# A graph network layer: ten of the gathered edge tiles fetched row by row by SyncE instead of by GpSimd's indirect DMA

### What does this kernel compute?

```python
def reference(x, src, dst, W1a, W1b, ln1_g, ln1_b, w, ln2_g, ln2_b, W2a, W2b):   # x: 12500 x 128 fp32
    h = relu(layernorm(x))                          # 212500 edges (src, dst), sorted by dst, self loops included
    msg = relu(h[src] @ W1a.T) @ W1b.T
    sums = segment_sum(msg, dst, num_segments=12500)
    cnt = segment_sum(ones, dst, num_segments=12500)
    agg = layer_norm(sums / maximum(cnt, 1.0), ln1_g, ln1_b)
    fx = layer_norm(h + (h - agg) * w, ln2_g, ln2_b)
    return x + relu(concatenate([fx, agg], axis=1) @ W2a.T) @ W2b.T
```

### What does the change do?

Ten edge tiles, the last of the fourth chunk in periods 5, 8, ..., 32, are no longer fetched by GpSimd. SyncE loads each of their 1280 row numbers from `idx` on chip into a register and issues a DMA of one row of 512 bytes from the table. The rows land in the first ten slots of `x_src`, which are free once their own rows have been normalised (`e_hs`). The first 128 rows are issued before the store of node tile 0, the others 15 at a time behind the store of each node tile and the load that follows it. TensorE waits for all rows of a tile (`rows_in`) and takes it from `x_src`. On ScalarE a wait is added in the branch of the program that isn't taken for this input.

```diff
--- before.py
+++ after.py
@@ -38,6 +38,9 @@
 
 CAT = tuple(sum(CHS[:c]) for c in range(NCH))
 HALF = CAT[NCH // 2]
+
+BYROW = 10
+ROWS = 15
 WIDTH = 704
 ROW = 386
 
@@ -101,6 +104,14 @@
         g, last = divmod(s - NPRE, NCH // 2)
         return g if last == NCH // 2 - 1 and k == chunk_tiles(s) - 1 and 0 <= g < NRAW else None
 
+
+    def row_of(s, k):
+        r, c = divmod(s - NPRE, NCH)
+        i, off = divmod(r - 5, 3)
+        return i if c == 3 and k == chunk_tiles(s) - 1 and off == 0 and 0 <= i < BYROW and s < NM else None
+
+    row_tiles = [PRE + (5 + 3 * i) * PER + DN + CAT[3] + CHS[3] - 1 for i in range(BYROW)]
+
     def raw_tile(g):
         return PRE + g // 2 * PER + DN + (TICKS if g % 2 else HALF) - 1
 
@@ -108,7 +119,7 @@
     fills, filled = {}, {}
     for s in range(NS):
         for k in range(chunk_tiles(s)):
-            if raw_of(s, k) is None:
+            if raw_of(s, k) is None and row_of(s, k) is None:
                 fills[s % 4, k] = fills.get((s % 4, k), 0) + 1
                 filled[s, k] = fills[s % 4, k]
 
@@ -366,6 +377,7 @@
         sums_set = sem("sums_set")
         xn_in = [sem(f"xn_in{i}") for i in range(4)]
         first_in, x_src_in = sem("first_in"), sem("x_src_in")
+        rows_in = [sem(f"rows_in{i}") for i in range(3)]
         e_var, e_std, e_rstd, e_norm, e_hs, e_turned, e_copied, e_made, e_msg = (
             sem(n) for n in ("e_var", "e_std", "e_rstd", "e_norm", "e_hs", "e_turned", "e_copied", "e_made", "e_msg"))
         u_h, u_hw, u_mixed, u_shift, u_shift2, w_spread = (
@@ -461,11 +473,23 @@
                 sp.wait_ge(u_res, t + 1)
                 sp.dma_start(out[ds(t * P, rows), :], res[q][0:rows, :]).then_inc(res_out[q], 16)
 
+
+            def fetch_row(n):
+                i, e = divmod(n, P)
+                if e == 0:
+                    sp.wait_ge(e_hs, i + 1)
+                    if i >= 3:
+                        sp.wait_ge(rows_in[i % 3], 16 * P * (i // 3))
+                row = sp.value_load(idx[e:e + 1, row_tiles[i]:row_tiles[i] + 1], min_val=0, max_val=N - 1)
+                sp.dma_start(x_src[e:e + 1, i, :], table[ds(row, 1), :]).then_inc(rows_in[i % 3], 16)
+
             sp.wait_ge(flag_set, 1)
             flag = sp.value_load(flag_i[0:1, 0:1], min_val=0, max_val=1)
             with sp.If(flag == 0):
                 load_tile(0, 0)
                 load_tile(1, 1)
+                for n in range(P):
+                    fetch_row(n)
                 late = next(t for t in range(NT) if lane[t] > 1)
                 for t in range(NT):
                     if start[t] + 22 > start[late] and (t == 0 or start[t - 1] + 22 <= start[late]):
@@ -477,6 +501,8 @@
                     for i in range(t + 1, NT):
                         if before[i] == t:
                             load_tile(i, lane[i], last=i == NT - 1)
+                    for n in range(P + ROWS * t, min(P + ROWS * (t + 1), P * BYROW)):
+                        fetch_row(n)
                 for q in range(4):
                     sp.wait_ge(res_out[q], 16 * lane.count(q))
             with sp.Else():
@@ -673,12 +699,17 @@
                 nc.tensor.matmul(psC[s % 2], ones[:, :], hot_sum[:, s % 4, :], start=True, stop=True)
 
             def add_tile(s, k):
+                rows = gat[:, s % 4, k * D:(k + 1) * D]
                 if raw_of(s, k) is not None:
                     pe.wait_ge(e_msg, raw_of(s, k) + 1)
+                elif row_of(s, k) is not None:
+                    i = row_of(s, k)
+                    pe.wait_ge(rows_in[i % 3], 16 * P * (i // 3 + 1))
+                    rows = x_src[:, i, :]
                 else:
                     pe.wait_ge(got[s % 4][k], 16 * filled[s, k])
                 n = chunk_tiles(s)
-                last = nc.tensor.matmul(psS[s % 2], gat[:, s % 4, k * D:(k + 1) * D], hot[:, s % 4, k, :],
+                last = nc.tensor.matmul(psS[s % 2], rows, hot[:, s % 4, k, :],
                                         start=k == 0, stop=k == n - 1)
                 if k == n - 1:
                     last.then_inc(chunk_used, 1)
@@ -991,6 +1022,7 @@
                         act.wait_ge(c_low, NB)
             with act.Else():
                 act.wait_ge(g_sum, ET)
+                act.wait_ge(sums_set, 1)
 
                 def one_node(t, q, n):
                     for f in (take_sums, std_sum, scale_sum, node_h, scale_agg, std_mix, scale_mix, scale_fx, relu_hidden):
```

### What does the profiler show before the change?

The page is one execution under the profiler, slowest core; times in us unless marked ns, Lnnn a source line. Parts: engine busy times, 40 slices in busy tenths (PEclk is TensorE's granted clock), DMA queues, the critical chain, the costliest instruction groups (busy, mean ns, idle before and its releaser), DMA issues.

```text
span 1550.6 us, 35594 instructions
## 1 busy us (share of the span) xinstructions
PE 1403.8 (91%) x9509; PEld 1064.4 (69%) x9509; DVE 1216.6 (78%) x4759; ACT 1070.5 (69%) x2625; POOL 1165.2 (75%) x1195
## 2 busy tenths in 40 slices
PE   3643899999999999999999999999999999999987
PEld 3632677777777677677767777677767777677655
DVE  5879788888888888788878888788878888787743
ACT  3926777777777777677767777777767777677623
POOL 7768777777777777777777777777777777777774
PEclk7965799999999999999999999999999999999995
DMA  8831122222222222222222222222222222222221
GB/s 215 221 92 43 45 56 67 63 62 61 62 64 60 63 64 63 60 64 64 62 60 63 63 62 64 56 64 64 63 59 65 62 64 63 60 64 62 62 66 40
DMA packets 97866, 107.64 MB, mean 69 GB/s; under 512 B 24710, under 2 KB 78714, under 8 KB 97674
## 3 DMA queue, kind: packets, MB, share of 16 engines
q0 software_dynamic: 37920, 77.74, 19.5%
q1 hardware_dynamic: 59754, 27.67, 6.4%
HBM read 92.50 MB, written 12.82 MB: 68 GB/s over the span
## 4 chain that ended last, share of the span: by engine, by line
POOL 57%; issue 19%; PE 13%; DVE 8%; ACT 1%; DMA 1%; DVEq 1%; SPq 0%; ACTq 0%; POOLq 0%
POOL gh L528 57%; PE ps L703 5%; PE ps L692 2%; PE ps L681 2%; PE ps L599 1%; DVE blocks L1165 1%; DVE ones_hot L1217 1%; DVE mem L1204 1%; DVE mem L1200 1%; ACT blocks L866 1%; PE ps L590 0%; DVE st L1136 0%; DVE hot_sum L1230 0%; DMA gh<-in_src_dram 0%; DVE gh L1224 0%
## 5 line engine op out<-in xcount | busy, mean ns | idle before, releaser
L528 POOL DMA_INDIRECT gh<-messages,idx x1121 | 1101.5, 983 | 346.1 <-issue 340.4
L866 ACT CAST blocks<-ps 128x396 f32 (+1 forms) x1428 | 720.7, 505 | 309.2 <-PE ps L692 215.3
L703 PE MATMUL ps<-mem,blocks 128*128 128x385 bf16 x3332 | 720.1, 327 | 0.0
L681 PEld LDWEIGHTS ps<-gh 128*128 128x128 f32 x2370 | 410.3, 196 | 116.5 <-DMA gh<-messages,idx 66.4
L692 PE MATMUL ps<-ones_hot 128*128 128x396 bf16 (+1 forms) x1428 | 439.3, 333 | 37.9 <-ACT blocks L866 20.3
L681 PE MATMUL ps<-gh 128*128 128x64 f32 x2370 | 427.0, 264 | 29.4 <-DMA gh<-messages,idx 26.8
L1217 DVE TENSOR_SCALAR ones_hot<-iota_r,key 128x396 bf16<-128x396 f16 (+1 forms) x1428 | 445.7, 331 | 0.8 <-issue 0.4
L703 PEld LDWEIGHTS ps<-mem,blocks 128*128 128x128 bf16 x3332 | 325.0, 98 | 166.7 <-issue 0.5
L692 PEld LDWEIGHTS ps<-ones_hot 128*128 128x128 bf16 x1428 | 161.1, 114 | 78.6 <-issue 35.5
L1230 DVE TENSOR_REDUCE hot_sum<-gh 128x64 f32<-128x384 f32 x215 | 160.0, 744 | 0.2
L1238 DVE TENSOR_TENSOR nodes<-nodes,ps 128x128 f32 x215 | 61.7, 287 | 104.7 <-PE ps L681 68.2
(11 more groups left out here) (199 smaller groups left out, 1566.5 us busy)
## 6 DMA issues: line engine op xcount, KB each, us to landing
gh<-messages,idx POOLq DMA_INDIRECT x1121, 3.0
nodes<-in_x_dram SPq DMA_DIRECT2D x95, 64.0 KB
out_dram<-nodes SPq DMA_DIRECT2D x95, 64.0 KB
mem<-in_x_dram SPq DMA_DIRECT2D x13, 448.0 KB
messages<-mem SPq DMA_DIRECT2D x12, 448.0 KB, 3.5
messages<-blocks SPq DMA_DIRECT2D x2, 448.0 KB, 3.0
mem<-in_x_dram,idx POOLq DMA_INDIRECT x54
gh<-in_src_dram SPq DMA_DIRECT2D x1, 768.0 KB
```

The source lines that it names most:

```text
L528: return nc.gpsimd.indirect_dma_start(out=gat[:, s % 4, k * D:(k + 1) * D], out_offset=None, in_=table, in_offset=bass.IndirectOffsetOnAxi ...
L681: last = nc.tensor.matmul(psS[s % 2], gat[:, s % 4, k * D:(k + 1) * D], hot[:, s % 4, k, :], start=k == 0, stop=k == n - 1)
L703: last = nc.tensor.matmul(psD, A[:, hi, 0:DCOL], parts[:, hi, 0:3 * D + 1], start=hi == 0, stop=hi == NT - 1)
L866: nc.scalar.copy(A[:, hi0:hi1, ds(at, DWIN)], psA[b % 2][:, 0:n].rearrange("p (i c) -> p i c", c=DWIN)).then_inc(taken, 1)
```

### What were the times without the change?

| | |
|---|---|
| time before, median of 3 runs | 1549.63 us (1546.68 to 1550.77) |
| the profiled execution, its own time | 1552.69 us |
| its span | 1550.6 us |
| PE busy | 1403.8 us (91%) |
| DVE busy | 1216.6 us (78%) |
| POOL busy | 1165.2 us (75%) |
| ACT busy | 1070.5 us (69%) |
| granted TensorE clock, mean | 0.953 |
| chain of waits, by engine | POOL 57%, issue 19%, PE 13%, DVE 8% |
| DMA traffic | 107.64 MB, mean 69 GB/s |

### What was predicted before the run?

SyncE was to become the bound: rows begin at 172.7 us, 128 take 131 us, 77 tiles at 16.1 us take 1240 us, to about 1544 us; plus 236 us gives 1780 us, range 1580 to 2000 us.

### Did it help?

The kernel now needs 35.7% more time.

The kernel after the change takes 2101.48 us (median of 4 runs, 2098.97 to 2101.87); the kernel before took 1548.2 us beside it. The ratio is 1.3568 (95% interval 1.3544 to 1.3593): 553 us slower. The prediction had the direction and the bound right, but expected 232 us and not 553.

A forecast was written before the change was run, and what follows sets the result against it.

The forecast's parts named there:

- GpSimd bounds the kernel before: Where the change acts, GpSimd issues one gathered tile after another, some 1.25 us per tile, with TensorE having room to follow.
- ten gathers less: On GpSimd, the change saves 10 x 1.25 = 12.5 us, at best an end near 1537 us.
- SyncE becomes the bound: In SyncE's in-order queue, a node tile with 15 rows needs 16.1 us, against one every 14.0 us before.
- the weight of a row's time: Over SyncE's 1280 single-row fetches, each 0.05 us of a row is worth 64 us of kernel time.
- the size of a row: On SyncE, one fetched row costs 0.90 to 1.10 us, about 1.02 us with the small moves between.
- the rest of a node tile's turn: On SyncE, a node tile's store and load take 0.8 us besides its 15 rows.
- The stretch behind the last row: After the rows end at about 1544 us, 256 us less about 20 us regained: 236 us to the end.
- the register load: Per row on SyncE, loading the row number: 0.276 us on ScalarE, 0.473 us in SyncE's one sample.
- the DMA issue: Per row on SyncE, 0.344 us for a whole tile and hardly less for a row.
- the range check and the assertion: Per row on SyncE, range arithmetic of 0.174 us and its assertion of 0.029 us.
- the residual add: It waits for the load for tile t+2, queued behind the rows on SyncE; then VectorE and TensorE stop.
- the many small DMAs: Rival in the experiments: the row DMAs' traffic, landing or TensorE's wait for 128 of them is the trouble; no chance given.

### Why the change made it slower, and where the prediction failed

The main cause, outright: SyncE needs 1.25 us for a fetched row (register load 0.50, range check 0.147, assertion 0.018, address 0.042 and 0.029, DMA issue 0.271, and 0.25 between the six). With 15 rows, a store and a load it needs 20.0 us for a node tile, where a node tile had been finished every 14.0 us. From 340 to 1874 us SyncE waited for another engine only once, for 0.3 us. The loads of later node tiles stand in that queue, ScalarE's normalisation waits 488.1 us for them, TensorE and VectorE wait behind it, and GpSimd waits 611.0 us for buffers. With all the row DMAs kept but their addresses constant, so that register load, check and address arithmetic were gone, the kernel took 1540.5 us instead of 2101.5.

Right: that GpSimd bounds the kernel before, at 1.25 us for a gather, and that ten gathers less are worth at most 12.5 us. With the constant addresses, which cut SyncE's time per row to 0.30 us, the kernel was 11 us faster than before (ratio 0.9933, 0.9914 to 0.9952).

Right: that SyncE becomes the bound, through the node tiles' loads behind the rows, until the buffers that GpSimd fills ahead run out. The chain of waits turned from 57% GpSimd to 63% SyncE.

Right: the weight of a row's time. The forecast counted 128 rows and 77 tiles of 15, so 1283 us of kernel for each us of a row. With five loads put ahead of five DMAs a row took 0.215 us less and the kernel 273 us (1268 for one us); with the range check left out, 0.279 us and 352 us (1262). Each of these two was run once; both differences are far above the 3 us within which the four runs of the change agree.

Wrong, and the step that failed: the size of a row, forecast as 1.02 us, was 1.25 us. The forecast summed the durations of a row's instructions to 0.90 to 1.10 us, and that sum was good, since the six medians add up to 1.00 us. It left out the time between them, 0.03 to 0.05 us behind each of six, 0.25 us in all; only 0.02 us or so was added, for small moves. In the trace of before such time could be seen, behind a DMA issue. SyncE's timeline of the kernel before has it at the store of a node tile and the load behind it:

```profile
325.56 0.34 SPq L462 DMA_DIRECT2D out_dram<-nodes  x1
325.95 0.43 SPq L457 DMA_DIRECT2D nodes<-in_x_dram  x1
```

The store ends at 325.90 us and the load starts 0.05 us later, though SyncE waits for nothing there. The missed 0.23 us a row are 0.23 x 1283 = 295 us.

A smaller part of the same term: the rest of a node tile's turn was forecast as 0.8 us, the durations of a store and a load. It is 20.03 - 15 x 1.25 = 1.28 us. Store and load with what lies behind them take 0.88 of it; the rest are pauses of about 0.35 us that SyncE makes once in some twenty rows, 61 of them over the run. 77 tiles make that 0.48 x 77 = 37 us. Together the two make 332 us. In the trace the rows run from 172.8 to 1874.1 us, 1701 us where 131 us for the first 128 rows and 1240 us for the 77 tiles were forecast, 330 us more. The stretch behind the last row, forecast as 236 us, took 2101.5 - 1874.1 = 227 us, 9 us less. 330 - 9 = 321 us, which is what 2101.5 exceeds 1780 by.

Within the 1.00 us the parts were not as forecast either: the register load was put between 0.276 us (ScalarE's) and 0.473 us (SyncE's only sample), and was 0.497 us, some 0.12 us above the middle, while the DMA issue was put at 0.344 us and was 0.271 us, and the range check and the assertion were 0.04 us shorter than forecast. These misses nearly cancel, so the good sum was partly luck.

A detail that was wrong: the late load was expected to be waited for by the residual add. The trace has ScalarE's normalisation of the same rows wait for it, earlier in the node tile, so there is less slack. This shows in a run in which SyncE keeps up in the steady part but not at the start: with the register loads and their range checks kept and the row DMAs left out, the 128 loads at the start moved the first store from 224.0 to 242.7 us, ScalarE waited 13.5 us once, and the kernel was 7 us slower than before (ratio 1.0047, 1.003 to 1.0064) for all that GpSimd ran ahead.

Ruled out: that the many small DMAs are the trouble. All 1280 stayed in the kernel with the constant addresses, which took 1540.5 us, and GpSimd's gathers took 972 ns in the changed kernel against 983 ns before.

Left open: why a register load takes 0.50 us in the loop over rows and 0.27 us elsewhere. Moving loads away from a DMA issue made them fast, but with the row DMAs left out most loads right behind a DMA issue were fast too (median 0.278 us), so the issue ahead is not the whole cause.

### What carries over to other kernels?

A sequencer with nothing to do is not free capacity: price each small instruction by its start-to-start time in the trace, gaps included, multiply it by the count, and hold the sum against the interval at which that engine's other duties come. Here the limit was (14.0 - 1.3) / 15 = 0.85 us a row, and a row took 1.25 us to save GpSimd a hundredth as much, 1.25 us per 128 rows. Whatever shares an in-order queue with time-critical loads delays them by its whole length, so ask for the first consumer of such a load, not for the last.

### What did the runs show of the hardware that was not expected?

- A register load on SyncE took 0.270 us behind other register work, and 0.50 us behind the DMA issue of the row before. Five loads ahead of five DMAs had one of 0.53 us and four of 0.27 us. With the row DMAs left out, a load right behind the DMA issue of a node tile took 0.278 us in median, against 0.460 us at the same place in the change; what sets the two apart is not shown. The Trainium skill, in DMA: Bandwidth & Descriptors, section Latency and other measured facts, gives about 600 ns as the floor of such a load and says that the compiler unrolls four times by default to amortise it. Here the loads, from on-chip memory, went below that floor in every position, so the measurement decides; that grouping them pays is what the run with five in a row shows.
- The issue of one row of 512 bytes took 0.24 to 0.27 us in median; that of 64 KB, 128 times the bytes, took 0.34 to 0.43 us.
- TensorE's granted clock fell with its idling. The windows of the kernel after, at the first stall (us from the start, length, busy time and instructions of PE, PEld, DVE, ACT and POOL, granted clock, DMA share, GB/s):

```profile
200.00:230.00 30.00, 28.90 (x203) 21.97 (x203) 26.20 (x109) 22.03 (x55) 23.15 (x23) 1.00 0.20 52
230.00:260.00 30.00, 4.04 (x30) 3.09 (x28) 1.47 (x6) 2.32 (x7) 12.41 (x14) 0.63 0.12 32
260.00:290.00 30.00, 0.00 (x0) 0.00 (x0) 0.00 (x0) 0.00 (x0) 0.00 (x0) 0.50 0.00 1
```

It is 1.00 (2.4 GHz) in the window in which TensorE is busy, and 0.50 (1.2 GHz) in the one in which it stands still; the 0.63 between is a mean over both levels. Over the changed kernel the mean was 0.846, against 0.953 before. That it was a consequence and not the cause is read from SyncE, which waited for another engine once between 340 and 1874 us, for 0.3 us; TensorE is 9% of the chain that ended last.
